# Late weight loads behind the first block's tokens, and a last attention task with five score banks

**Profile.** The page is one execution under the profiler, slowest core; times in us unless marked ns, Lnnn a source line. Parts: engine busy times, 40 slices in busy tenths (PEclk is TensorE's granted clock), DMA queues, the critical chain, the costliest instruction groups (busy, mean ns, idle before and its releaser), DMA issues.

```text
span 1663.8 us, 33357 instructions
## 1 busy us (share of the span) xinstructions
PE 1559.0 (94%) x13184; PEld 1035.4 (62%) x13184; DVE 1192.0 (72%) x2796; ACT 903.2 (54%) x1778; POOL 811.3 (49%) x370
## 2 busy tenths in 40 slices
PE   4899999999999999973999999999999999999997
PEld 4778888888888888753455555555545555555532
DVE  3567776777767777773988788878887888868830
ACT  3545555555555555521066666666665666656664
POOL 4011111211111101002158898879887987887886
PEclk9999999999999999995589999999999999989999
DMA  6003223332232211234636666586585666757443
GB/s 128 18 19 94 82 82 82 94 82 81 73 86 76 77 55 41 79 94 116 151 77 159 152 136 152 116 197 128 120 182 120 142 154 137 178 117 163 102 84 70
DMA packets 96523, 178.63 MB, mean 107 GB/s; under 512 B 24988, under 2 KB 58832, under 8 KB 85456
## 3 DMA queue, kind: packets, MB, share of 16 engines
q1 hardware_dynamic: 83840, 102.67, 23.3%
q0 software_dynamic: 11568, 73.01, 21.7%
q10 hardware_dynamic: 960, 0.82, 0.2%
HBM read 66.37 MB, written 47.97 MB: 69 GB/s over the span
## 4 chain that ended last, share of the span: by engine, by line
PE 49%; DVE 3%; ACT 1%; DMA 0%; issue 0%; POOLq 0%; SPq 0%; ACTq 0%; DVEq 0%
PE ab L1408 16%; PE ab L1354 14%; PE ab L1323 13%; DVE part_max L1557 2%; PE ab L1382 2%; PE ab L1366 2%; PE ab L1337 1%; ACT probs L1481 1%; PE ab L1330 0%; DMA ks<-scr_hi 0%; DVE res L1594 0%; POOLq L1198 0%; SPq L1221 0%; DVE wide L1573 0%; DVE inv_rows L1579 0%
## 5 line engine op out<-in xcount | busy, mean ns | idle before, releaser
L1557 DVE TENSOR_REDUCE part_max<-ab 128x1 f32<-128x512 f32 x960 | 594.8, 682 | 130.0 <-PE ab L1323 127.8
L1481 ACT ACTIVATE probs<-ab 128x512 f32<-128x512 f32 x960 | 499.5, 602 | 289.0 <-PE ab L1408 285.0
L1531 POOL TENSOR_TENSOR prob_sum<-prob_sum,probs 128x2048 f32<-128x2048 f32 x118 | 548.8, 4651 | 55.2 <-ACT probs L1481 28.2
L1323 PE MATMUL ab<-ks,qs 96*128 96x512 f32 x960 | 405.8, 436 | 14.1 <-DMA ks<-scr_hi 11.9
L1408 PE MATMUL ab<-qs,ks 98*128 98x512 f32 x960 | 406.9, 430 | 5.0 <-ACT probs L1481 5.0
L1408 PEld LDWEIGHTS ab<-qs,ks 98*128 98x128 f32 x960 | 182.6, 192 | 225.5 <-ACT probs L1481 119.4
L1354 PE MATMUL ab<-probs,vs 128*32 128x512 f32 x1920 | 257.9, 609 | 0.0
L1323 PEld LDWEIGHTS ab<-ks,qs 96*128 96x128 f32 x960 | 191.8, 200 | 75.5 <-DVE part_max L1557 30.4
L271 POOL TENSOR_SCALAR resid<-h,res_scale,shift 128x256 f32<-128x256 f32 x64 | 35.2, 563 | 398.0 <-DVE shift L840 398.0
L120 POOL DMA_INDIRECT emb<-in_emb,index x64 | 61.5, 961 | 249.0 <-PE tb L381 233.3
L873 DVE TENSOR_TENSOR attn_t<-four,mask 128x512 f32<-128x512 f32 x128 | 82.3, 685 | 31.5 <-PE four L453 30.2
(11 more groups left out here) (178 smaller groups left out, 2557.6 us busy)
## 6 DMA issues: line engine op xcount, KB each, us to landing
probs<-probs POOLq DMA_DIRECT2D x59, 1024.0 KB, 7.1
ks<-scr_hi SPq DMA_DIRECT2D x70, 256.0 KB, 5.9
scr_hi<-hi SPq DMA_DIRECT2D x52, 256.0 KB, 3.5
scr_lo<-lo SPq DMA_DIRECT2D x52, 256.0 KB, 3.2
ks<-scr_lo SPq DMA_DIRECT2D x35, 256.0 KB, 6.4
vs<-scr_v SPq DMA_DIRECT2D x35, 256.0 KB, 7.6
scr_v<-v SPq DMA_DIRECT2D x16, 512.0 KB, 4.4
qs<-scr_hi SPq DMA_DIRECT2D x112, 64.0 KB, 7.5
```

The costliest lines, as they stand in the source:

```text
L1323: pe.matmul(max_bank[i % 3][:, :], qs[g % 3][0:ROWS, qt * P:qt * P + P], ks[slot[load_of[g][qt // QB]]][0:ROWS, j * 512:j * 512 + 512], st ...
L1481: act.activation(probs[:, kt % RING, j * 512:j * 512 + 512], score_bank[i % 3][:, :], ACT.Exp, scale=SCALE).then_inc(sem("unit_emptied"), 1)
L1531: pool.tensor_tensor(acc, other, probs[:, kt % RING, :], ALU.add)\
L1557: dve.tensor_reduce(part_max[:, r % 2, qt, j:j + 1], max_bank[i % 3][:, :], AX.X, ALU.max)\
```

**Old kernel.**

| what | value |
|---|---|
| time, median of 3 runs (lowest to highest) | 1662.44 us (1657.91 to 1665.35) |
| profiled execution: time, span | 1665.5 us, 1663.8 us |
| TensorE matmuls, busy | 1559.0 us (94%) |
| VectorE, ScalarE, GpSimd, busy | 1192.0, 903.2, 811.3 us |
| mean granted TensorE clock | 0.953 |
| GpSimd addition of a tile (L1531) | 4651 ns, 118 of them |
| VectorE addition to the residual (L1594), in the last 114 us | 692 ns |
| one key tile's sums on TensorE (L1366 x8), in the chain at the end | 0.86 us |

**Reference program.**

```python
h = tok(x, emb_0..3, proj_0..3)                       # (4, 2048, 256)
# linear attention, 8 heads, feature map exp(+-(q w + b)) on q and k
h = h + attn(layernorm(h), Wq, Wk, Wv, Wo, fmq, fmk, rms_w)
# per quarter e of the tokens: q, k, v from the first 256 >> e columns
attn = softmax(q @ k.T * d ** -0.5)                   # 8 heads, 2048 x 2048
out  = (attn @ v)[quarter e, : 256 >> e] @ o_w + o_b
h = h + ffn(layernorm(h))                             # the residual, too
```

**Modification.** At the start, the loads of `Wv`, the three weights of the second attention, `Wo` and the biases wait until the first block's gathers have landed, and the twelve small columns go ahead of them; TensorE does `combine` ahead of the first block's transposes, with ScalarE's and VectorE's roundings in that order; ScalarE makes the second block's normalised tokens ahead of the first block's values and of `Wo`'s rounding. In the last task, the scores go round in five banks (the three, and two that held the maxima); TensorE sums six key tiles (10 to 15) where it summed five, and GpSimd makes six additions where it made seven; behind it VectorE multiplies the output with the inverse sums where GpSimd did, and the two projections go to two banks, the second without a wait for the first one's addition.

```diff
@@ -311,12 +311,14 @@
...
                     sp.dma_start(dst[:, :, :], rows(a[name])).then_inc(sem("combined_loaded"), 16)
+                for j in range(4):
+                    for dst, name in ((bq_feat, "fmq_b"), (bk_feat, "fmk_b"), (rms_col, "rms_w")):
+                        sp.dma_start(dst[DH * j:DH * j + DH, 0:1], column(a[name])).then_inc(sem("by_head_loaded"), 16)
+
+                sp.wait_ge(sem("gathered0"), 16 * TB)
                 for dst, name, what in ((wv_t, "Wv_t", "wv"), (fq_t, "q_w_t", "fq"), (fk_t, "k_w_t", "fk"),
...
                     sp.dma_start(dst[:, :, :], rows(a[name])).then_inc(sem(what + "_loaded"), 16)
-                for j in range(4):
-                    for dst, name in ((bq_feat, "fmq_b"), (bk_feat, "fmk_b"), (rms_col, "rms_w")):
-                        sp.dma_start(dst[DH * j:DH * j + DH, 0:1], column(a[name])).then_inc(sem("by_head_loaded"), 16)
                 sp.dma_start(wo_t[:, :, :], rows(a["Wo_t"])).then_inc(sem("wo_loaded"), 16)
@@ -607,8 +609,8 @@
...
 
+                combine()
                 embeddings(0)
-                combine()
                 tokens_in(0)
@@ -774,10 +776,10 @@
...
                 rounded(["proj", "proj_tail"])
-                embeddings(0)
                 for k in range(KD):
...
                     rounded([f"wq{k}", f"wk{k}"])
+                embeddings(0)
                 tokens_in(0)
@@ -789,11 +791,11 @@
...
                     feature(0, j)
+                first_norm(1)
+                attn_values(0)
+                first_normed(1)
                 act.wait_ge(sem("wo_scaled"), 1)
                 rounded(["wo"])
-                attn_values(0)
-                first_norm(1)
-                first_normed(1)
                 for n in range(BLOCKS + 1):
@@ -1010,9 +1012,8 @@
...
                 c.link(dve.memset(state[:, :, :], 0.0))
-                split(["proj", "proj_tail"])
+                split(["proj", "proj_tail", "wq0", "wk0", "wq1", "wk1"])
                 embeddings(0)
-                split(["wq0", "wk0", "wq1", "wk1"])
                 tokens_in(0)
@@ -1070,7 +1071,7 @@
...
     def by_pe(g):
-        return [14, 15] if g < TASKS - 1 else [11, 12, 13, 14, 15]
+        return [14, 15] if g < TASKS - 1 else [10, 11, 12, 13, 14, 15]
 
@@ -1082,7 +1083,7 @@
...
     def by_pool(g):
-        return [0, 1, 4, 2, 7, 5, 10, 8] + ([13, 11] if g < TASKS - 1 else [])
+        return [0, 1, 4, 2, 7, 5] + ([10, 8, 13, 11] if g < TASKS - 1 else [8])
 
@@ -1169,6 +1170,8 @@
...
 
+        last_bank = score_bank + max_bank[1:3]
+
         qs = [sb(f"qs{i}", [P, T], F32R) for i in range(3)]
@@ -1373,7 +1376,7 @@
...
                         pe.wait_ge(sem("w_loaded"), 64)
-                    if units_before[g] + u:
+                    if units_before[g] + u and not (g == TASKS - 1 and u):
                         pe.wait_ge(sem("projected_added"), units_before[g] + u)
@@ -1389,6 +1392,14 @@
...
                         i = order.index(unit)
+                        if g == TASKS - 1:
+                            if i >= len(last_bank):
+                                pe.wait_ge(sem("unit_emptied"), sem_base(g) + i - len(last_bank) + 1)
+                            elif i < 3:
+                                pe.wait_ge(sem("unit_emptied"), sem_base(g) - NU + last_in_bank(i) + 1)
+                            else:
+                                pe.wait_ge(sem("max_reduced"), NMAX * TASKS)
+                            return last_bank[i % len(last_bank)]
                         if i >= 3:
@@ -1442,7 +1453,7 @@
...
                 for u in range(len(projection(TASKS - 1))):
-                    project(TASKS - 1, u, max_bank[0])
+                    project(TASKS - 1, u, max_bank[u])
 
@@ -1478,7 +1489,8 @@
...
                         act.wait_ge(sem("unit_done"), count)
-                        act.activation(probs[:, kt % RING, j * 512:j * 512 + 512], score_bank[i % 3][:, :],
+                        src = last_bank[i % len(last_bank)] if g == TASKS - 1 else score_bank[i % 3]
+                        act.activation(probs[:, kt % RING, j * 512:j * 512 + 512], src[:, :],
                                        ACT.Exp, scale=SCALE).then_inc(sem("unit_emptied"), 1)
@@ -1545,7 +1557,6 @@
...
                     turn(g)
-                normalise(TASKS - 1)
 
@@ -1614,8 +1625,11 @@
...
                 back(TASKS - 1)
+                dve.wait_ge(sem("inv_back"), TASKS)
+                dve.wait_ge(sem("projected"), units_before[TASKS - 1])
+                dve.tensor_tensor(o_out[:, :], o_raw[:, :], inv_rows[:, :], ALU.mult).then_inc(sem("out_ready"), 1)
                 for u in range(len(projection(TASKS - 1))):
-                    project(TASKS - 1, u, max_bank[0])
+                    project(TASKS - 1, u, max_bank[u])
```

**Outcome.** The edit saved 0.76% of the run time.

The changed kernel takes 1649.98 us, the median of 11 runs (1644.91 to 1656.9), and the kernel before, run beside it, 1663.86 us (1657.91 to 1669.14, 11 runs): a ratio of 0.9924, 95% interval 0.9905 to 0.9943. That is faster by 0.76%, 12.6 us of 1662.4. The recorded ratio is not the quotient of the two medians, which would be 0.9917, or 13.9 us; gains in us are worked out from the ratios where a ratio stands beside them. The profiled execution after has a span of 1648.3 us at a mean granted clock of 0.953, as before.

A forecast was written before the change was run, and what follows sets the result against it. TensorE was taken to bound the kernel's middle, which the change leaves alone; it acts at the two ends. Terms of 6 + 7 + 2 = 15 us took 1662.4 to 1648; the forecast was 1649 us, range 1641 to 1657.

The forecast's parts named there:

- 6 us at the start: Start of the kernel: gathers at about 12 us and `combine` inside that wait, 5 us; second block's normalisation earlier, perhaps 1.
- 7 in the last task: Last task: five banks take 0.6 us off 16 steps, 9.6 less 0.86, but GpSimd caps the gain at 7 us.
- 2 at the tail: Tail: a 0.7 us VectorE product replaces 1.29 and a hop; second projection skips a wait, may keep higher clock: 2 us.
- The forecast's second part: Start: `combine`, which delayed the first projection to 21.52 us, goes inside the wait for gathers; 5 us with the earlier gathers.
- The second block's normalised tokens: Start: later roundings let the second block's normalisation start earlier, perhaps 1 us.
- Its small waits shrink: Last task: GpSimd's small waits shrink, so tile 13 starts some 5 us earlier, part of the 7 us.
- The cap: Last task: tile 13 needs the slot that GpSimd's fifth addition reads, ending near 1637.9 us, which limits the five banks' gain.
- The steps behind the wait: Last task: the three steps behind tile 13 gain 2 us, part of the 7 us.
- The way to a slower time: GpSimd's additions hold exponentials, 8 us remain; half-clock stretch between stages lasts one 41.6 us slice longer, costing 21: 1675 us; chance of slower 0.05.

**Why the time came out as forecast, and the last task did not.**

The forecast was 1649 us, from a sum of 6 us at the start, 7 in the last task and 2 at the tail (1662.4 less 15 is 1647.4, where the sum was put down as 1648 and the forecast as 1649). Measured were 1649.98 us, a gain of 0.76% (0.57 to 0.95%). The direction and the size of the whole were right. That the total came so near is in part luck: the last task gave 5.5 us less than its term, the start and the tail somewhat more than theirs by the figures below, and the forecast was 1.6 us more careful than its own sum.

**The larger part of the measured gain comes from the start.** The change's start alone, on the old last task, takes 1653.4 us against 1661.73, a recorded ratio of 0.9954 (0.9936 to 0.9972): 7.6 us of 12.6. The change's last task and tail alone make 0.9974 (0.9956 to 0.9992), 4.3 us. The two intervals overlap, so the order of the two parts is likely and not certain; the traces agree with it as far as they go: the first task's output was copied 3.9 to 11.3 us earlier in the five kernels with the new start than in the two with the old, and the last task and the tail together took 4.5 us less in the profiled execution after than in the one before.

**The start: 6 us forecast, 7.6 measured (4.7 to 10.6, which holds the 6).** The forecast let the first gathers land at about 12 us where they had landed at 15.92, since a megabyte of weights shared the DMA engines with them: the first transposes now start at 12.12. With the loads of the weights put back ahead, and all else of the change kept, they start at 15.80. The Trainium skill says in "DMA: Bandwidth & Descriptors", section "Queues, rings and completion order", that each DMA engine goes round-robin between the queue rows that have work for it; these two times agree with that, and no run here shows the round-robin itself. The forecast's second part, that `combine` (the products of the query and key weights with the feature maps) would vanish into the wait for the gathers, is right too: it starts at 8.02, 0.32 us of the wait are left, and the first projection starts 5.8 us earlier (21.52, 15.70) where 5 were forecast. The second block's normalised tokens, forecast to come perhaps 1 us earlier, now cost TensorE a wait of 0.49 us where it was 2.65. How the loads and the order of the work share this gain is open. With the weights put back the first chunk starts at 49.23 us, between the change (46.34, and 45.1 to 47.2 in the other kernels with the new start) and the old order (51.21 and 53.99); but the first task's output was copied at 883.7 us, no later than with the weights behind the gathers (878.9 to 885.6), and the median of that kernel is 1649.18 us. So no time shows that moving the loads gained anything at the end; the new order of the work may have given all of it.

**The last task: 7 us forecast, 1.5 measured.** The step that failed is "Its small waits shrink, so I let tile 13 start some 5 us earlier". Tile 13 started 38.16 us behind the task's first exponentials before (1638.71 less 1600.55) and 37.30 after (1626.84 less 1589.54): 0.9 us earlier. The cap was named rightly, the addition on GpSimd that frees tile 13's slot, but I had counted only the additions' time. That addition also needs a DMA that adds tile 6 to tile 5, issued behind three additions and a product, and it had waited for this DMA before the change too, although the profile's row for that wait names ScalarE. GpSimd's small waits did shrink, so that the DMA was issued 2.3 us earlier in the task (25.63 us behind the first exponentials before, 23.37 after); but it took 9.2 us to land where it had taken 7.0, and the addition started at 32.75 us where it had started at 32.76. So ScalarE's wait, 0.6 us at each tile, was not removed; most of it was collected in one of 6.30 us at tile 13. With that DMA issued one addition earlier, and no engine's work changed, it landed in 6.9 us, tile 13 started at 34.19 us, and the last task took 43.94 us instead of 49.45. With tiles 5 and 6 summed on TensorE, so that no addition stood in the way, it took 44.78. So five banks can give the 7 us, and the lateness of one DMA takes 5.5 of them back; with three banks put back the last task took 51.74, 2.3 more than with five. These figures are of one trace each; the times of the two kernels that mend the wait, 1646.67 and 1647.17 us, are lower than 1649.98, but their intervals overlap with that of the change.

**The steps behind the wait: 2 us forecast, 0.6 measured.** From tile 13's exponentials to the inversion it was 12.77 us before and 12.15 after, and 9.75 in the kernel that issued the DMA earlier. TensorE stood while tile 13 waited, and the granted clock fell to 0.50, the level of 1.2 GHz, from 1627 to 1633: values and sums took 1.87 and 1.71 us there and 0.99 and 0.86 a tile later. The forecast priced each step at full clock. The Trainium skill, "TensorE: Matmul & The Clock Gate", section "What's actually happening", has it that "the default state is throttled, and activity releases the throttle"; the trace agrees, the clock 0.50 behind the stand of TensorE, and 1.00 in the same stretch of the kernel with the earlier DMA, where ScalarE's wait was 3.19 us and TensorE did not stand.

**The tail: 2 us forecast, 3.0 measured in this pair of traces.** The product on VectorE and one hop less are worth 0.8 (from the end of the inverse's transpose to the first projection 1.55 us before, 0.78 after), and the projections with their additions 2.3 (4.99, 2.72). More than a microsecond of the latter is the clock, and not sure: the eight projection matmuls took 1.99 us in the changed kernel, and 3.17 at a lower clock with the DMA issued earlier. The new tail took 9.3 us in two kernels and 10.3 to 11.0 in four, the old one 12.32 and 13.07, so 2 us is nearer to what most profiles show.

**The way to a slower time did not come.** The forecast's rival, a longer stretch at half clock between the stages, shows in no profile: the page of every kernel has two slices at half clock there, as before.

**Why the DMA took longer.** In the last task of all eight profiles, every such DMA that had landed before SyncE issued a store of 256 KB to the output took 6.9 to 7.0 us, also where the next such DMA was issued 5.1 us behind it (the kernel before, the start alone, three banks put back). Every one that was still under way when the store was issued took 7.5 to 9.2. In the changed kernel the store comes earlier in the task, 29.4 us behind the first exponentials instead of 35.1, and 6.0 us behind the issue of this DMA. So the store is the likely reason; no run moved it alone. How the start's gain divides between loads and order stays open.

**What to carry to other kernels.**

More buffers ahead of an engine give their gain only until the next resource that must come free; follow the slot that a late tile needs back through its reader and on to the DMA that the reader itself waits for, and issue that DMA when its inputs are ready and not when the issuing engine's other work is done. Ask of each wait in a row what else that instruction waits for: the kernel before named ScalarE where this DMA was the last to come. A wait removed in many small pieces can come back as one long one, and here a long one on TensorE cost twice, by itself and by the clock of 0.50 behind it. What has no reader until later can be loaded behind what the first compute needs: moving a megabyte behind the gathers brought them forward by 3.8 us, though no time here shows that this gained anything at the end, so follow such a gain to a late landmark before counting it.

**What the runs showed of the hardware.**

The spread between runs of one kernel follows the granted clock: the changed kernel took 1644.91 us at a mean clock of 0.959 and 1656.9 at 0.949, and its four runs above 1655 us are the four at 0.949 or less. One part of it can be seen: behind a projection of sixteen small matmuls (outputs of 64x64 and 32x32), which starts between 1457 and 1471 us in the eight profiles, in the middle of work that keeps TensorE busy without a gap, the clock fell to half, for some 13.6 us in the profiled execution before, for 3.4 after, and for some 10 with the three banks put back. Windows of the kernel before, then of the changed one (width, busy time of PE, granted clock, DMA share, GB/s):

```profile
1472.00:1476.00 4.00, 4.00 (x12) 0.50 0.00 0
...
1468.00:1472.00 4.00, 4.00 (x21) 0.75 0.16 33
1472.00:1476.00 4.00, 4.00 (x22) 1.00 0.97 197
```

A difference of 5 us between two profiles, a good third of the gain looked for here, can be such a fall and nothing that the change did; what a stretch costs is better read between landmarks on either side of it.
